# A decoder layer on eight cores: loads in the order of use, a narrow beta weight, W's masked copies on ScalarE, a new plan of each engine's order

## The chip, the cores and the metric

The kernel runs on the 8 cores of one Trainium2 chip. Each core computes 128 of the 256 rows of one of 4 sequences (two cores share a sequence). The metric is the device time in microseconds (us) of the slowest core. Engines are called TensorE (PE in the profile), VectorE (DVE), ScalarE (ACT), GpSimd (POOL) and SyncE (SP, which here only starts DMAs).

## What is computed

Cut to what matters, for x of (4, 256, 256) and a context of (4, 256, 128):

```python
# attention: 16 heads of 16, delta rule, step by step over 256 positions
q, k, v = l2n(x @ Wq) * dh**-0.5, l2n(x @ Wk), silu(x @ Wv)
beta = sigmoid(x @ Wb)                       # one number per position and head
S = S + k_t (beta_t * (v_t - S^T k_t))^T ;  o_t = S^T q_t
x = layernorm(x + rmsnorm(o) @ Wo)
# state space scan over the context, gated by x
u = silu(conv4(in_proj_w @ ctx)) ; dt, B, C = split(x_proj_w @ u)
delta = softplus(dt_proj_w @ dt + dt_proj_b)
state = state * exp(delta * A) + (delta * u) * B_t ;  y_t = state . C_t   # 16 states
x = layernorm(x + (y + D * u) * silu(x))
# mixture of experts: 2 shared and 16 routed experts of 176, top 4
x = layernorm(2 * x + sum_e gate_e * relu(x @ w1_e + b1_e) @ w2_e + ...)
```

## The kernel before

All engines run straight lists of instructions, written out in `decoder_layer` (L296) and put in order by a small planner, `Plan.play` (L109), from the estimated duration of each step, its predecessors, and which of 8 PSUM banks it takes and frees. The steps are named, and the names are used below.

**Start.** SyncE loads `xk` (x transposed and Wk), `const` and `qvb` (Wq, Wv, and Wb with every column repeated 16 times) and then later weights; ScalarE starts the loads of `cx` (context and in_proj), `xproj` and `dtproj`. TensorE computes the projections k, q, b, v (`project`, L614), the conv's input `xe`, and the squared norms `ssk`, `ssq`. VectorE does the conv (`conv`, L1014) and scales k and q (`kn`, `qn`).

**Attention in chunks of 16 positions.** Products P0 to P3 on TensorE (L598) feed VectorE (L1137, L1141), which then solves triangular systems (`solve`, L1061: steps solve0 to solve2, L1070 to L1097). Of the result ScalarE makes `tile_t` (L862), TensorE makes UW0 to UW3 (L663), each W is copied with the mask of its head (`tile_w`, L1147 on VectorE), and then come GQ0 to GQ3 on TensorE (L672, L598) and top0 to top3 on VectorE (L1158). With them the recurrence over the chunks runs: S0 to S14 on TensorE (L609), between them the copies mv0 to mv15 on ScalarE (L906). S(c) needs mv(c), top of its quarter, and W of the next chunk's quarter. O (L609), osq, osum, ors, on and wo (L709) give the output, and ln0, ln1, lnorm the first norm.

**State space scan.** `rows` and `dt` on TensorE (L564, L572), the softplus on ScalarE (L839 to L845) and GpSimd (L504 to L506), `du` on GpSimd (L508). The 16 states go in 8 steps i of 2: decay i on ScalarE (L856), dbu i (L444, on GpSimd for i of 0 to 3, on VectorE for 4 to 7), scan i (L1044) and add i (L1050) on VectorE, sum i on TensorE (L582). Decay i waits for scan i-2. SyncE writes B and C to DRAM and reads them back into all partitions (`bc`).

**Tail.** y_out, gate, yT (L716), the second norm, scores, gates, the hidden layer (L745), its transposes (`turn`, L756) and the output (L767). TensorE also runs matmuls of zeros (L592, `keep_awake`), `FILL[...]` of them ahead of a named step: 9 ahead of k and of wo1, 8 ahead of P0 and dt, 38 ahead of UW0, 26 ahead of yT. They stand in its order like any other instruction.

## Time and profile before

| | |
|---|---|
| time, median of 3 runs (lowest to highest) | 141.72 us (141.26 to 142.17) |
| the profiled execution's own time | 141.84 us |
| its span on the slowest core, core 6 | 139.5 us |
| spans of all cores | 137.4 to 139.5 us |
| granted clock of TensorE, mean of core 6 | 0.836 |
| busy, of core 6's span | PE 78%, PEld 52%, DVE 60%, ACT 36%, POOL 14% |

The page and the rows of the trace are read so: a row of the timeline gives the start, the time, the engine and line, output and inputs by the program's names (`bank` is PSUM; `hst_all` holds the states; `early` is the buffer of the first loads), how many instructions are merged in it, and in brackets how long the engine was idle before it and what ended that idle time; "issue" is a wait for nothing that the profile shows. The time on the core is the span; the metric is 2.3 us longer than it in this execution (141.84 - 139.5).

### The profile page before, as it was taken

What the parts mean: (1) busy time and instruction counts of PE and PEld (TensorE: products, weight loads), DVE (VectorE), ACT (ScalarE), POOL (GpSimd) and SP (SyncE); (2) the same over time, 40 slices, a digit from 0 to 9 for tenths busy, and PEclk for the clock granted to TensorE, in tenths of its full rate; (3) what the DMA queues carried; (4) which work ended last, traced back from release to release, by engine and by line L of the source; (5) the groups of instructions that cost most, each with busy time, mean ns of one, the idle gap of its engine ahead of it and who ended that gap; (6) DMA issues with size and microseconds to landing.
All of it is one profiled execution on the core that took longest, in us unless ns stands there. A gap on an engine that the chain in (4) does not pass through costs nothing. (4 is left out here: it accounts for less than half of the span.)

```text
span 139.5 us, 3726 instructions; the slowest of 8 cores (137.4 to 139.5 us)
## 1 busy us (share of the span) xinstructions
...
## 2 busy tenths in 40 slices
...
PEclk9977999999996595555555559995999999999998
...
DMA packets 8650, 14.24 MB, mean 102 GB/s; under 512 B 641, under 2 KB 6331, under 8 KB 8507
## 3 DMA queue, kind: packets, MB, share of 16 engines
q1 hardware_dynamic: 8203, 13.64, 36.3%
...
## 5 line engine op out<-in xcount | busy, mean ns | idle before, releaser
L592 PE MATMUL bank<-zeros 128*128 128x512 bf16 x110 | 27.1, 400 | 1.4 <-DVE zeros L1248 1.2
L1044 DVE TENSOR_TENSOR_SCAN hst_all<-decay,hst_all 128x1024 f32<-128x1024 f32 x8 | 20.4, 2544 | 1.3 <-POOL hst_all L444 1.2
L592 PEld LDWEIGHTS bank<-zeros 128*128 128x128 bf16 x113 | 11.2, 101 | 14.6 <-issue 2.3
L856 ACT ACTIVATE decay<-delta,neg_a 128x255 f32<-128x255 f32 x32 | 13.6, 495 | 6.2 <-DVE hst_all L1044 4.7
L582 PE MATMUL bank<-hst_all,const 128*128 128x256 f32 x32 | 13.4, 576 | 2.8 <-DVE hst_all L1050 2.8
L745 PE MATMUL bank<-w,x3T 128*128 128x352 f32 x36 | 11.8, 464 | 0.0
L609 PE MATMUL bank<-mv,steps 64*32 64x16 f32 x496 | 9.7, 212 | 2.6 <-ACT mv L906 2.1
L514 POOL TENSOR_SCALAR ln_r<-ln_mv 128x1 f32<-128x1 f32 (+1 forms) x3 | 0.7, 222 | 77.4 <-DVEq L1007 41.3
L767 PE MATMUL bank<-w,hst_all 128*128 128x256 f32 (+1 forms) x50 | 11.6, 381 | 0.1
L582 PEld LDWEIGHTS bank<-hst_all,const 128*128 128x128 f32 x32 | 8.7, 290 | 5.3 <-DVE hst_all L1050 3.6
L444 POOL TENSOR_TENSOR hst_all<-du,bc_b 128x1024 f32<-128x1024 f32 x4 | 11.3, 2853 | 0.1
L609 PEld LDWEIGHTS bank<-mv,steps 64*32 64x32 f32 x496 | 8.1, 146 | 5.9 <-issue 2.9
L767 PEld LDWEIGHTS bank<-w,hst_all 128*128 128x128 f32 (+1 forms) x50 | 9.4, 190 | 2.1 <-ACT hst_all L961 0.4
L626 PE MATMUL bank<-early 128*128 128x256 f32 x32 | 8.6, 416 | 2.2 <-DMA early<-in_xk 2.2
L906 ACT ACTIVATE mv<-bank 128x64 f32<-128x64 f32 x16 | 3.5, 219 | 16.0 <-PE bank L609 12.5
L961 ACT ACTIVATE hst_all<-bank 128x512 f32<-128x512 f32 (+1 forms) x7 | 3.9, 551 | 14.5 <-PE bank L756 14.3
L626 PEld LDWEIGHTS bank<-early 128*128 128x128 f32 x32 | 6.2, 200 | 5.1 <-DMA early<-in_xk 3.1
L598 PE MATMUL bank<-vkp,tile_w 32*32 32x32 f32 x256 | 4.8, 237 | 4.4 <-issue 4.4
L1236 DVE TENSOR_TENSOR bc_b<-bank,early 128x352 f32<-128x352 f32 x9 | 4.7, 523 | 5.6 <-PE bank L745 5.0
L1158 DVE SCALAR_TENSOR_TENSOR steps<-bank,const,steps 128x256 f32<-128x256 f32 x16 | 6.6, 475 | 2.4 <-PE bank L598 2.4
L598 PEld LDWEIGHTS bank<-vkp,tile_w 32*32 32x32 f32 x256 | 4.1, 149 | 7.2 <-issue 7.2
L745 PEld LDWEIGHTS bank<-w,x3T 128*128 128x128 f32 x36 | 6.4, 190 | 2.6
...
## 6 DMA issues: line engine op xcount, KB each, us to landing
...
late<-in_late SPq DMA_DIRECT2D x1, 528.0 KB, 10.9
```

The lines of the kernel that those rows point to most:

```text
L444: return engine.tensor_tensor(h, du[:, :, :].unsqueeze(1).broadcast_to([P, NS, 2, L]), bc_b[:, NS * i:NS * i + NS, :].unsqueeze(2).broadca ...
L582: mm = pe.matmul(o[:, 0:2 * OWN].rearrange("p (e t) -> p e t", e=2), ident, hst[i % NH][:, n, :, L - OWN:L], start=(i == 0 and n == 0), st ...
L592: pe.matmul(bank[IDLE_BANK][:, 0:IDLE_N], zeros[:, 0:P], zeros[:, :], start=True, stop=True)
L598: mm = pe.matmul(o[to:to + TP, at], stationary[r].rearrange("p g n -> p (g n)"), moving[r], start=start, stop=True, skip_group_check=True)
L609: mm = pe.matmul(out_at(half, odd, slice(to, to + TP)), steps[r, odd, place(half, c), kind, :, :].rearrange("p g n -> p (g n)"), mv[r, 2 * ...
L626: mm = pe.matmul(to, w, xT[:, kt, :], start=(kt == 0), stop=(kt == KT - 1))
L745: mm = pe.matmul(o[:, 0:FB], x3T[:, kt, :], w1[:, kt, FB * j:FB * j + FB], start=(kt == 0), stop=(kt == KT - 1))
L767: pe.matmul(o[:, 0:D], hT[r, f, :], w2[r, f, :], start=(f == 0), stop=False)
L856: act.activation(decay[i % 2][:, n, e, 1:L], delta[:, e, 1:L], ACT.Exp, scale=neg_a[:, e, NS * i + n:NS * i + n + 1]).then_inc(s_decay, 1)
L1044: dve.tensor_tensor_scan(h, flat(decay[i % 2][:, :, :, :]), h, 0.0, ALU.mult, ALU.add).then_inc(s_scan, 1)
L1158: note(dve.scalar_tensor_tensor(out=to, in0=o, scalar=state_mask[:, HT * odd + g:HT * odd + g + 1], in1=to, op0=ALU.mult, op1=ALU.add))
L1236: link(dve.tensor_tensor(h, take(key)[:, 0:FB], b1[:, FB * j:FB * j + FB], ALU.add))
```

## The change

1. **Loads.** SyncE starts all of them, in the order xk, wq (Wq alone), const without the identity, cx, wvb (Wv and Wb), xproj, dtproj, the identity, and then as before. ScalarE starts none.
2. **Narrow beta weight.** Wb is loaded as 16 columns; GpSimd repeats each 16 times in SBUF (step `wb`), and TensorE's step b waits for it.
3. **W's masked copies** (UW on VectorE, one instruction of 128x256 each) go to ScalarE, two of 128x128 each. mv no longer waits for them by a semaphore of its own, since they stand ahead of it.
4. **decay waits for delta**, not for du; `neg_a` and `du` are steps of their own.
5. **The plan**: other durations for most steps, loads as predecessors, no preference by stage, and a table LATER that shifts single steps. Code that computes is otherwise the same, and so are the FILL counts.

```diff
-WIDTHS = dict(ident=P, blk=P, eye16=C, mask_p=C, bias=6, head_mask=HT, head_minus=HT, time_mask=2 * HT, state_mask=2 * HT, convw=2 * DC, convb=2,
-              dtb=2, alog=2 * DS, dskip=2, onorm=1, own=2)
+WIDTHS = dict(blk=P, eye16=C, mask_p=C, bias=6, head_mask=HT, head_minus=HT, time_mask=2 * HT, state_mask=2 * HT, convw=2 * DC, convb=2,
+              dtb=2, alog=2 * DS, dskip=2, onorm=1, own=2, ident=P)
 COLS, C_ALL = {}, 0
+WQ, WV, WB = D, D, H
...
-SSM = ("decay", "dbu", "scan", "add", "sum", "bc")
-AHEAD = {"ssm": 0.0, "else": 20.0}
+W_ENGINE = "act"
+LOADS = dict(xk=5.4, wq=.9, const=.5, ctx=.9, wvb=1.0, rest=1.0, late=2.5)
 POOL_DBU = range(0, 4)
+LATER = {
+    ("act", "P1", 0): 4, ("act", "b", 0): 8, ("act", "decay", 2): -0.3, ("act", "decay", 5): -1, ("act", "mv11", 0): -1,
...
-            k = min(open_, key=lambda k: (ways[k][0], -way[k] - AHEAD[stage(k[1])]))
+            k = min(open_, key=lambda k: (ways[k][0] + LATER.get(k, 0.0), -way[k]))
...
+        tw.append(op(W_ENGINE, f"UW{q}", 0, .5, [uw[q], *tw[-1:]]))
+        gq.append(op("pe", f"GQ{q}", 0, 2.1, [tw[q], *gq[-1:]], takes=[f"GQ{q}"], ins=66))
...
+    neg_a = op("act", "neg_a", 0, .5, [tables])
+    kept = op("sp", "rows", 0, .3, [dtlo], lag=3.3)
+    bcs = [op("sp", "bc", j, .9, [kept], lag=4.5) for j in range(NBC)]
...
+    delta = op("pool", "dt", 0, 4.4, [dt])
+    du = op("pool", "du", 0, 1.3, [delta])
...
-            sp.dma_start(const[:, :], const_d).then_inc(s_const, 16)
-            sp.dma_start(qvb[:, :, :], qvb_d.rearrange("(k p) n -> p k n", p=P)).then_inc(s_qvb, 16)
+            sp.dma_start(wq[:, :, :], wq_d.rearrange("(k p) n -> p k n", p=P)).then_inc(s_wq, 16)
+            sp.dma_start(const[:, 0:C_ALL - P], const_d[:, 0:C_ALL - P]).then_inc(s_const, 16)
+            sp.dma_start(cx[:, :], ctx_d).then_inc(s_ctx, 16)
+            sp.dma_start(wvb[:, :, :], wvb_d.rearrange("(k p) n -> p k n", p=P)).then_inc(s_wvb, 16)
+            sp.dma_start(xproj[:, :, :], xproj_d.rearrange("(e p) k -> p e k", p=P)).then_inc(s_xproj, 16)
+            sp.dma_start(dtproj[RTD:RTD + DR, :], dtproj_d).then_inc(s_dtproj, 16)
+            sp.dma_start(const[:, C_ALL - P:C_ALL], const_d[:, C_ALL - P:C_ALL]).then_inc(s_ident, 16)
...
+                pool.nop().then_inc(s_delta, 1)
+
+            def step_inputs():
...
+            pool.wait_ge(s_wvb, 16)
+            pool.tensor_copy(wb.rearrange("p k (h n) -> p k h n", n=DH),
+                             wvb[:, :, D:D + H].unsqueeze(3).broadcast_to([P, KT, H, DH])).then_inc(s_wb, 1)
...
-                    pe.wait_ge(s_qvb, 16)
+                    pe.wait_ge(s_wq if name == "q" else s_wvb, 16)
...
-                    act.wait_ge(s_du, 1)
+                    act.wait_ge(s_delta, 1)
...
+                if name[:2] == "UW":
+                    q = int(name[2])
+                    o = mn(take(f"R{q}")[:, 4 * CQ * DH:6 * CQ * DH])
+                    for g in range(HT):
+                        act.activation(tile_w[:, 2 * CQ * q:2 * CQ * q + 2 * CQ, g, :], o, ACT.Copy,
+                                       scale=head_minus[:, g:g + 1]).then_inc(s_tile_w, 1)
...
-                    act.wait_ge(s_tile_w, c // CQ + 1)
...
-            act.dma_start(cx[:, :], ctx_d).then_inc(s_ctx, 16)
-            act.dma_start(xproj[:, :, :], xproj_d.rearrange("(e p) k -> p e k", p=P)).then_inc(s_xproj, 16)
-            act.dma_start(dtproj[RTD:RTD + DR, :], dtproj_d).then_inc(s_dtproj, 16)
...
-                if name[:2] == "UW":
-                    q = int(name[2])
-                    o = mn(take(f"R{q}")[:, 4 * CQ * DH:6 * CQ * DH])
-                    dve.tensor_tensor(tile_w[:, 2 * CQ * q:2 * CQ * q + 2 * CQ, :, :], o.unsqueeze(2).broadcast_to([P, 2 * CQ, HT, C]),
-                                      head_minus.unsqueeze(1).unsqueeze(3).broadcast_to([P, 2 * CQ, HT, C]), ALU.mult).then_inc(s_tile_w, 1)
...
-    wb = np.repeat(v["L0_attn_Wb"], DH, axis=1)
```

What the new plan does to the orders, at three places. First TensorE (PE) at the start. L626 is the projections (`early` is x and the weights; 4x64 is k or q or b, 16x16 is v), L555 is xe, L635 is ssk and ssq, L598 is the products P, L564 is rows. Before:

```order
L626 MATMUL bank<-early 128x4x64 x4
L555 MATMUL bank<-early 128x256 x2
L626 MATMUL bank<-early 128x4x64 x4
L635 MATMUL bank<-sq_k,const 128x512
L635 MATMUL bank<-sq_q,const 128x512
L626 MATMUL bank<-early 128x4x64 x4
L592 MATMUL bank<-zeros 128x512 x8
L598 MATMUL bank<-ekq,tile_k 32x48 x96
L626 MATMUL bank<-early 128x16x16 x4
L598 MATMUL bank<-ekq,tile_k 32x48 x32
L564 MATMUL bank<-u,xproj 104x256 x2
```

After (lines are 32 or 28 later: L658 projections, L583 xe, L667 norms, L626 products, L592 rows, L620 zeros):

```order
L658 MATMUL bank<-early 128x4x64 x8
L667 MATMUL bank<-sq_k,const 128x512
L667 MATMUL bank<-sq_q,const 128x512
L583 MATMUL bank<-early 128x256 x2
L658 MATMUL bank<-early 128x4x64 x4
L620 MATMUL bank<-zeros 128x512 x8
L626 MATMUL bank<-ekq,tile_k 32x48 x64
L658 MATMUL bank<-early 128x16x16 x4
L626 MATMUL bank<-ekq,tile_k 32x48 x64
L592 MATMUL bank<-u,xproj 104x256 x2
```

xe now stands behind q and both norms, and v between P1 and P2 instead of between P2 and P3.

Second, ScalarE (ACT) from v's activation on. L884 copies from the products, L936 to L938 are rows, L890 is `times` (4 instructions), L839 to L842 begin the softplus. Before:

```order
L876 ACTIVATE v_silu<-bank 128x512
L932 ACT_TABLE_LOAD
L884 ACTIVATE vkp<-bank 128x8x16
L936 ACTIVATE dtlo<-bank 8x256
L937 ACTIVATE rows<-bank,const 32x128
L938 ACTIVATE rows<-bank 32x128
L833 ACTIVATE neg_a<-const 128x32
L834 ACTIVATE neg_a<-neg_a 128x32
L890 ACTIVATE steps<-vkp,const 128x64x16 x4
L839 ACTIVATE delta<-bank,const 128x256
L840 ACTIVATE sp_l<-bank,const 128x256
```

After (L910 is v, L972 to L974 rows, L918 a copy from a product, L873 to L879 the softplus):

```order
L910 ACTIVATE v_silu<-bank 128x512
L968 ACT_TABLE_LOAD
L972 ACTIVATE dtlo<-bank 8x256
L973 ACTIVATE rows<-bank,const 32x128
L974 ACTIVATE rows<-bank 32x128
L918 ACTIVATE vkp<-bank 128x8x16
L867 ACTIVATE neg_a<-const 128x32
L868 ACTIVATE neg_a<-neg_a 128x32
L873 ACTIVATE delta<-bank,const 128x256
L874 ACTIVATE sp_l<-bank,const 128x256
L873 ACTIVATE delta<-bank,const 128x256
```

The softplus now stands ahead of three of the copies and of `times`, which follow it.

Third, VectorE (DVE) from `vt` (L1132) on. L1147 is W's copy, L1044 a scan, L1050 an add, L1158 x8 two tops, L444 a dbu. Before:

```order
L1132 STREAM_TRANSPOSE vkp<-v_silu 128x4x4x2x16
L1147 TENSOR_TENSOR tile_w<-bank,const 128x256 x2
L1044 SCALAR_TENSOR_TENSOR hst_all<-decay,hst_all 128x1024
L1158 SCALAR_TENSOR_TENSOR steps<-bank,const,steps 128x16x16 x8
L1147 TENSOR_TENSOR tile_w<-bank,const 128x256
L1044 SCALAR_TENSOR_TENSOR hst_all<-decay,hst_all 128x1024
L1147 TENSOR_TENSOR tile_w<-bank,const 128x256
L1044 SCALAR_TENSOR_TENSOR hst_all<-decay,hst_all 128x1024
L1158 SCALAR_TENSOR_TENSOR steps<-bank,const,steps 128x16x16 x8
L1050 TENSOR_TENSOR hst_all<-hst_all,bc_c 128x4x128
L1044 SCALAR_TENSOR_TENSOR hst_all<-decay,hst_all 128x1024
L1050 TENSOR_TENSOR hst_all<-hst_all,bc_c 128x4x128
```

After (L1169 vt, L1081 scan, L1087 add, L1190 top, L458 dbu):

```order
L1169 STREAM_TRANSPOSE vkp<-v_silu 128x4x4x2x16
L1081 SCALAR_TENSOR_TENSOR hst_all<-decay,hst_all 128x1024
L1087 TENSOR_TENSOR hst_all<-hst_all,bc_c 128x4x128
L1081 SCALAR_TENSOR_TENSOR hst_all<-decay,hst_all 128x1024
L1087 TENSOR_TENSOR hst_all<-hst_all,bc_c 128x4x128
L1081 SCALAR_TENSOR_TENSOR hst_all<-decay,hst_all 128x1024
L1087 TENSOR_TENSOR hst_all<-hst_all,bc_c 128x4x128
L1190 SCALAR_TENSOR_TENSOR steps<-bank,const,steps 128x16x16 x8
L1081 SCALAR_TENSOR_TENSOR hst_all<-decay,hst_all 128x1024
L1087 TENSOR_TENSOR hst_all<-hst_all,bc_c 128x4x128
L458 TENSOR_TENSOR hst_all<-du,bc_b 128x1024 x2
```

W's four copies are gone, three scans with their adds stand ahead of top0 and top1, and top2 (not shown) comes only behind scan 5.

## Rows read from the trace of the kernel before

**Rows 1.** The chain that ended last, core 6: start us, us, what
```profile
93.11 4.58 PE bank L582 x12
...
97.70 4.53 PE bank L592 x21
...
103.31 0.23 PE bank L716 x2
```

**Rows 2.** The page's slices, TensorE's granted clock in tenths
```profile
PEclk9977999999996595555555559995999999999998
```

**Rows 3.** Timeline of core 6: start us, us, engine, line, operation; [idle before <-releaser]
```profile
7.38 2.76 PE L626 MATMUL bank<-early 128*128 128x256 f32 x8 [2.19 <-DMA early<-in_xk]
...
11.85 1.98 PE L626 MATMUL bank<-early 128*128 128x256 f32 x8
...
12.01 1.00 DVE L1019 TENSOR_SCALAR u<-bank,const 128x256 f32<-128x256 f32 x2 [1.90 <-PE bank L555]
...
13.04 2.69 DVE L1023 SCALAR_TENSOR_TENSOR u<-bank,const,u 128x255 f32<-128x255 f32 x6
...
17.77 0.69 DVE L1122 SCALAR_TENSOR_TENSOR ekq<-two,bank 128x512 f32<-128x512 f32 x1 [0.71 <-ACT two L872]
```

**Rows 4.** The same view of core 0
```profile
5.80 3.78 PE L626 MATMUL bank<-early 128*128 128x256 f32 x8 [0.60 <-DMA early<-in_xk]
```

**Rows 5.** Timeline of core 6 around the products P0 to P3
```profile
19.09 1.09 PE L598 MATMUL bank<-ekq,tile_k 32*32 32x48 f32 x84
...
23.91 0.46 PE L598 MATMUL bank<-ekq,tile_k 32*32 32x48 f32 x23 [2.81 <-issue]
...
27.69 1.09 DVE L1070 STREAM_TRANSPOSE a_own<-at_g 128x512 f32<-128x512 f32 x1
```

**Rows 6.** Timeline of core 6, ScalarE ahead of the softplus, GpSimd behind it
```profile
30.26 4.27 ACT L890 ACTIVATE steps<-vkp,const 128x1024 f32<-128x1024 f32 x4
...
39.19 1.27 POOL L504 TENSOR_TENSOR sp_w<-sp_w,sp_z 128x512 f32<-128x512 f32 x1 [38.37 <-ACT sp_w L845]
```

**Rows 7.** Two source lines: duration ns min/median/max, first and last start
```profile
L444 POOL TENSOR_TENSOR hst_all<-du,bc_b x4: 2352/2355/4349, 44.9 to 53.8; 128x1024 f32<-128x1024 f32 x4
...
L1044 DVE TENSOR_TENSOR_SCAN hst_all<-decay,hst_all x8: 2280/2288/4349, 47.4 to 88.8; 128x1024 f32<-128x1024 f32 x8
```

**Rows 8.** Timeline of core 6 where VectorE and GpSimd work at once
```profile
39.90 1.10 DVE L1096 TENSOR_TENSOR tt<-tt,beta_t 128x512 f32<-128x512 f32 x1
...
40.53 1.61 POOL L505 TENSOR_TENSOR sp_l<-sp_l,sp_w 128x512 f32<-128x512 f32 x1
...
41.04 1.08 DVE L1097 STREAM_TRANSPOSE at_g<-tt 128x512 f32<-128x512 f32 x1
...
47.38 4.35 DVE L1044 TENSOR_TENSOR_SCAN hst_all<-decay,hst_all 128x1024 f32<-128x1024 f32 x1 [1.21 <-POOL hst_all L444]
```

**Rows 9.** VectorE by line, 56.1 to 95.95 us: xcount | busy us, mean ns | idle
```profile
L1050 DVE TENSOR_TENSOR hst_all<-hst_all,bc_c 128x512 f32<-128x512 f32 x8 | 5.2, 675 | 0.5 <-DVE steps L1158 0.3 <-DVE ln_mv L1185 0.2
...
L444 DVE TENSOR_TENSOR hst_all<-du,bc_b 128x1024 f32<-128x1024 f32 x4 | 4.9, 1221 | 0.5 <-PE bank L582 0.5
...
L1158 DVE SCALAR_TENSOR_TENSOR steps<-bank,const,steps 128x256 f32<-128x256 f32 x8 | 3.3, 478 | 1.3 <-PE bank L598 1.3
...
L1147 DVE TENSOR_TENSOR tile_w<-bank,const 128x256 f32<-128x256 f32 x2 | 0.8, 412 | 0.2 <-DVE steps L1158 0.2
```

**Rows 10.** A stretch by window: busy us of each engine, clock, DMA
```profile
56.10:93.66 37.56, 28.13 (x701) 20.34 (x702) 32.92 (x40) 13.88 (x41) 1.35 (x3) 0.63 0.42 97
```

**Rows 11.** Timeline of core 6, the first and the last step of the recurrence
```profile
55.06 0.41 PE L609 MATMUL bank<-mv,steps 64*32 64x16 f32 x16
...
82.05 0.41 PE L609 MATMUL bank<-mv,steps 64*32 64x16 f32 x16
```

**Rows 12.** Timeline of core 6, one decay on ScalarE
```profile
69.31 1.70 ACT L856 ACTIVATE decay<-delta,neg_a 128x255 f32<-128x255 f32 x4 [1.24 <-DVE hst_all L1044]
```

**Rows 13.** Timeline of core 6, the feed-forward part
```profile
115.48 0.55 PE L756 MATMUL bank<-const,bc_b 128*128 128x128 f32 x3 [0.44 <-DVEq L1246]
```

More of the change, by code:

```diff
@@ L246, in work @@
-    dt = op("pe", "dt", 0, 1.0, [dtlo], takes=["dt"], ins=2)
-    dt = op("act", "dt", 0, 4.0, [dt], frees=["dt"])
-    du = op("pool", "dt", 0, 5.0, [dt])
-    zero = op("dve", "zero", 0, .2)
+    loads, last = {}, None
+    for name, us in LOADS.items():
+        last = loads[name] = op("load", name, 0, us, [last])
+    wb = op("pool", "wb", 0, 1.0, [loads["wvb"]])
+    xe = op("pe", "xe", 0, 1.9, [loads["ctx"]], takes=["xe"], ins=4)
+    eye = op("dve", "eye", 0, .4, [loads["const"]])
+    conv = op("dve", "conv", 0, 3.7, [xe], frees=["xe"])
@@ new lines, in work @@
+    lnorm, u, tables, norms = attention(op, eye, conv, loads, wb)
+    rows = op("pe", "rows", 0, 1.1, [u], takes=["xdbl"], ins=4)
+    dtlo = op("act", "rows", 0, 1.1, [rows], frees=["xdbl"])
+    neg_a = op("act", "neg_a", 0, .5, [tables])
+    kept = op("sp", "rows", 0, .3, [dtlo], lag=3.3)
+    bcs = [op("sp", "bc", j, .9, [kept], lag=4.5) for j in range(NBC)]
+    op("sp", "weights", 0, 5.0, [*bcs, ("act", "mv12", 0)])
+    dt = op("pe", "dt", 0, 1.1, [dtlo], takes=["dt"], ins=4)
+    dt = op("act", "dt", 0, 4.7, [dt, tables], frees=["dt"])
@@ L255, in work @@
-        scan[i] = op("dve", "scan", i, 2.35, [decay, dbu[i]])
-        add[i] = op("dve", "add", i, .65, [scan[i]])
-        sums[i] = op("pe", "sum", i, 1.0, [add[i], sums.get(i - 1)], takes=["ysum"] * (i == 0), ins=4)
+        dbu[i] = op("pool" if on_pool else "dve", "dbu", i, 2.85 if on_pool else 1.25, [du, bcs[NS * i // BCS], sums.get(i - NH), dbu.get(i - 1)])
+        scan[i] = op("dve", "scan", i, 2.35, [decay, dbu[i], scan.get(i - 1)])
+        add[i] = op("dve", "add", i, .65, [scan[i], add.get(i - 1)])
```

143 lines of the change are left out of this document (74 added, 69 removed), and 4 rows, old and new, of the table LATER.

## The prediction

> **What bounds the kernel now.** I read the chain of waits first, because it says when the end is decided. Its last common point is the last of the sums on TensorE: 12 fp32 matmuls until 97.7 us, then zeros (the 26 ahead of yT, 4.53 us for 21, so 0.216 each and 5.6 for 26), then yT at 103.2 [rows 1]. Behind yT stand 36.3 us of the 139.5 us span (norm, gates, experts), which the change hardly touches. So the question is when sum 7 ends: 97.5 now. Sum 7 waits for add 7 on VectorE, and the window ahead of that shows why it is late: VectorE is busy 32.92 of 37.56 us [rows 10]. VectorE is thus the bound from 44 to 96 us, and what counts is how early it starts on the scans and what it has to do or to wait for. The granted clock is low, 0.5 (1.2 of 2.4 GHz), through most of this stretch [rows 2], but TensorE is waited for there only at single points.
>
> Then the timeline of the start: VectorE can solve only at 27.69 and scan only at 47.38 [rows 5, 8]. What lies ahead of these two points is what the change moves.
>
> **The change, part by part** (core 6, the slowest).
>
> *Loads.* k starts when xk lands, at 7.38 on core 6 and at 5.80 on core 0, with the same code [rows 3, 4]. Now cx (128 x 512 fp32, 256 KB) no longer goes beside it. The ends are 5.8 (the best of before) and 7.38 (no gain); I take 6.4. An earlier k may run at the low clock, 3.78 us instead of 2.76 [rows 4, 3]; I take 3.3. q follows k directly (1.98), since xe, which fills most of the time from k's end at 10.14 to q's start at 11.85 [rows 3], now stands behind both norms; that needs wq, 256 x 256 fp32 or 256 KB, right behind xk. So q ends near 6.4 + 3.3 + 2.0 - 0.2 = 11.5 instead of 13.8: 2.3 us earlier (0.9 to 3.5). The norms follow as before, so qn ends at 18.46 - 2.3 = 16.2.
>
> *Conv and products.* The conv (12.01 to 15.73, 3.7 us [rows 3]) loses its cover: it stood ahead of kn, and now stands behind qn, 16.2 to 19.9. Behind it come the four products, two instructions of 128 elements each (by L1096's 1.10 for 512 about 0.27 an instruction, an estimate), and beta's transposition, like L1097's 1.08 [rows 8]: 3.2, which gives 23.1. TensorE's side: today it stands 2.81 us inside P2 for nothing that the profile shows ("issue"), up to 23.91 [rows 5], then v (2.0) and P3 follow. It ends 4.8 behind P0's start at 19.09 [rows 5]; I read it as code that is not there yet, so that it goes by the count of instructions and not by the step. With v ahead of P2 most of it lies beside v: P0 at 16.8, wait over at 21.6, P3 at 22.9. So the solve starts at 23.4 instead of 27.69, 4.3 earlier; if the wait ended no earlier than today, at 23.9, P3 would be at 25.2 and the solve at 25.7.
>
> *Beta weight and GpSimd.* The repeat of 512 elements is near the 1.27 us of a tensor_tensor of that size [rows 6], on an idle engine. b needs it only behind xe, near 14, and wvb is 1.4 MB into the loads: free. If wvb landed late it would hold P0 too, behind b in TensorE's order.
>
> *The port of VectorE and GpSimd.* The softplus on ScalarE is moved ahead of `times` (4.27) and ends, by P3's 22.9, rows and dt at 1.1 each (three sums took 4.58 at the lower clock [rows 1]), 8 zeros 1.7 and the softplus itself 4.6 (34.5 to 39.2), at 31.4 instead of 39.2 [rows 6]. GpSimd then works 31.5 to 37, beside the solve, where before it worked beside its tail. Where a scan and a dbu ran at once, each took 4.35 instead of 2.29 and 2.35 [rows 7, 8]: nearly no gain from running both. But L1096 took 1.10 beside two GpSimd instructions, while L505 took 1.61 instead of the 1.27 of L504 [rows 8, 6]. So 3.0 us of two-input work in the solve cost between 0.1 (L1096) and 3.0 (the scan's row) more; I take 1.0, nearer to L1096, the same kind of instruction. The Trainium skill, "SBUF — State Buffer", section "SBUF: two separate sides", says that an instruction of VectorE with two SBUF inputs and one of GpSimd exclude each other for a whole instruction. By that rule, the scan's row agrees (4.35 against 4.64 in a row) and L1096's does not; the solve would pay the 3.0.
>
> So: solve 23.4 + 14.4 (27.69 to 42.12 [rows 5, 8]) + 1.0 = 38.8, vt 39.5; GpSimd's du at 31.5 + 5.7 (39.19 to dbu 0's start at 44.9 [rows 6, 7]) + 1.0 = 38.2, dbu 0 (2.35) 40.5. Scan 0 starts at 40.5, 6.9 earlier than 47.38.
>
> *Three scans ahead of top0.* VectorE now does scans 0 to 2 and adds 0 to 2 first: 3 x 2.29 + 3 x 0.68 = 8.9 [rows 7, 9], beside dbu 1 to 3, 7.05. By the scan's row these add up: 16.0, up to 56.5 (54.1 if dbu 3 gets in only behind scan 2). Tops 0 and 1 take 3.3 [rows 9]: 59.8. Before, they were done at 56.1. So the recurrence starts later than today, at 58.2 instead of 55.06 [rows 11], but two scans and three adds more are done.
>
> *The rest of VectorE.* Its work from 56.1 to the end of add 7 is 32.9 + 0.7 [rows 10, 9]. Off go two scans (4.6), three adds (2.0) and W2 and W3 (0.8) [rows 7, 9]: 26.2. A W on ScalarE is two instructions of 128 elements, about 0.3 each by a decay's 1.70 for four of 255 [rows 12], and lies beside VectorE's scans. Small gaps add 1.0. Waits: 2.7, mostly ln1, whose wo1 stands behind 9 zeros (1.9) and wo0 in TensorE's order. So add 7 ends at 59.8 + 29.9 = 89.7, and sum 7, 1.4 behind it, at 91.1 instead of 97.5: 6.4 us. In the expert part all hidden blocks now go ahead of the first transposes, so a wait of 0.44 for VectorE goes [rows 13]: 0.4.
>
> **Sum:** 6.8 us off. The profiled execution took 141.84 us (span 139.5 and 2.3 around it), 0.12 above the median, 141.72. 141.72 - 6.8 = 134.9, say **135.0 us**.
>
> **The rivals.**
>
> *A. The sum above*, 135.0, give or take: landing 1.0 either way, clock 0.5, the wait in P2 up to 2.3, the port 0.9 less, waits 0 to 4. 131.5 to 138. Chance 0.56.
>
> *B. The port costs little.* L1096's row holds and dbu 3 gets in behind scan 2: 0.9 + 2.4 less, 131.7. Against it: the one scan that met a dbu. 0.12.
>
> *C. The port is exclusive.* The solve pays 3.0 instead of 1.0 and each dbu starts later; 2 more in the solve, 1 more in the scans: 138.0. For it: the scan's row. By the Trainium skill's page "SBUF — State Buffer" this is the case. 0.14.
>
> *D. The recurrence decides.* From S0 to S14 it takes 27.0 us today [rows 11], much of it waiting for VectorE's scans. My sum lets it take 22. If it again takes 27.0, S14 starts at 85.2. Behind S14's end (82.5) stand 15.0 us up to sum 7, of which dbu 7, add 4 and scan 7 (1.2, 0.7 and 2.3 [rows 7, 9]) now go ahead: 10.9. Sum 7 at 85.6 + 10.9 = 96.5, and all but 1.4 of the gain is lost: 140.3. 0.11.
>
> *E. Slower: ScalarE's line holds the recurrence.* Decays 5, 6 and 7 stand right ahead of mv3, mv7 and mv8, and each waits for a scan and then takes 1.7 [rows 12]; top2 and top3 come only behind scan 5. If all three lie on the recurrence, 5.1 more: S14 at 90.3, sum 7 at 101.6, 4.1 later, less 0.4: 145.4. It decides once S14 ends later than 97.5 - 10.9 = 86.6. Against it: each scan waited for is ahead of the step in VectorE's order too, so that the wait is mostly there anyway. 0.07.
>
> **How the numbers follow.** The likeliest is A, 135.0. 131.0 to 140.0 takes in A, B and C and leaves out D and E, 0.18. Over 1% is what a measurement of this kernel can tell from no change (the three runs differ by 0.6%). Faster by over 1% (below 140.3): A, B, C and a little of D, 0.83; within 1%: the rest of D and the edge of E, 0.10; slower 0.07.
>
> **What would show it.** In the profile after: k at 5.8 to 7.4, q directly behind it; the wait for "issue" in P2 under 1 us; the solve's first transposition at 23.4; scan 0 at 40.5, first top at 56.5, S0 at 58; scans 0 to 2 at 3.5 to 4.4 us each instead of 2.3; last sum at 91, yT at 96.8. The solve longer than 16 us speaks for C. S0 to S14 over 25 us speaks for D or E, ScalarE's idle time ahead of mv3, mv7, mv8 for E. It would be wrong altogether if the wait in P2 did not move with the order, or if wvb or wq landed so late that q or b waited for it.

## The result, and the profile after

| | before | after |
|---|---|---|
| median, us | 141.94 (141.26 to 147.11, 4 runs) | 146.39 (145.71 to 146.51, 4 runs) |
| ratio to before | | 1.032, 95% interval 1.0245 to 1.0394 |
| profiled execution, us | 141.84 | 146.51 |
| its spans, fastest and slowest core | 137.4 to 139.5 | 133.5 to 144.3 |

A ratio here and below leaves out executions over 1.5% above the fastest of their kernel, and those in which one half of the chip (cores 0 to 3 or 4 to 7) is over 1% behind the other at a lower clock.

The change makes the kernel 3.2% slower, where 4.7% faster was forecast. The table of cores of the kernel after says at once that two things happened. Four cores are faster than any core of before, the other four much slower, and those four have a lower mean clock:

```profile
core 0: 143.4 us, clock 0.738
core 1: 143.2 us, clock 0.725
core 2: 135.7 us, clock 0.841
core 3: 133.5 us, clock 0.815
core 4: 136.4 us, clock 0.858
core 5: 136.9 us, clock 0.820
core 6: 144.3 us, clock 0.728
core 7: 143.1 us, clock 0.750
```

**The granted clock.** The page's line of the clock on core 6, where [rows 2] of before shows 9s and 5s:

```profile
PEclk9998886688885557855555555688888888888887
```

The 8s are new. In windows of 1 us (window; busy us and instructions of each engine; granted clock, DMA share, GB/s), core 0 shows where they begin, and that the clock is still there late in the kernel:

```profile
8.00:9.00 1.00, 1.00 (x7) 0.87 (x6) 0.00 (x0) 0.51 (x1) 0.00 (x0) 1.00 0.88 188
9.00:10.00 1.00, 1.00 (x5) 0.52 (x3) 0.00 (x0) 0.42 (x1) 0.00 (x0) 0.91 0.79 249
10.00:11.00 1.00, 1.00 (x4) 0.41 (x3) 0.00 (x0) 0.57 (x2) 0.61 (x1) 0.81 1.09 369
120.00:121.00 1.00, 1.00 (x5) 0.52 (x5) 0.75 (x3) 0.00 (x0) 0.00 (x0) 0.81 0.00 0
```

The granted clock is 0.81, neither of the two usual levels (1.2 and 2.4 GHz), from about 10 us on cores 0 and 1 and from 11 us on cores 6 and 7. Core 3 has 1.00 in all four windows. What it costs is seen by the same work on core 6 and on core 3. First core 6 (timeline: start us, us, engine, line, operation), the zeros ahead of yT, yT, and two parts of the experts:

```profile
96.82 7.00 PE L620 MATMUL bank<-zeros 128*128 128x512 bf16 x26
103.65 0.43 PE L750 MATMUL bank<-const,y 128*128 128x128 f32 x2
...
113.11 8.84 PE L779 MATMUL bank<-w,x3T 128*128 128x352 f32 x24
...
125.97 6.48 PE L801 MATMUL bank<-w,hst_all 128*128 128x256 f32 x24
```

The same on core 3:

```profile
92.27 5.78 PE L620 MATMUL bank<-zeros 128*128 128x512 bf16 x26
97.88 0.38 PE L750 MATMUL bank<-const,y 128*128 128x128 f32 x2
...
106.63 7.34 PE L779 MATMUL bank<-w,x3T 128*128 128x352 f32 x24
...
117.38 5.34 PE L801 MATMUL bank<-w,hst_all 128*128 128x256 f32 x24
```

The zeros and the two parts of the experts are each 1.20 to 1.21 times as long on core 6. Behind yT stand 35.6 us on core 3 (133.5 - 97.88) and 40.65 on core 6, so 5.0 of the 10.8 us between them lie there, 1.2 in the zeros ahead of yT, and the other 4.6 ahead of those.

**Core 3, where the clock did not fall**, comes near the forecast. It is the fastest of the eight, though, and the only one whose first scan starts before 43 us. VectorE's timeline (solve, scans, first top), where [rows 5, 8] answer of before:

```profile
22.80 1.08 DVE L1107 STREAM_TRANSPOSE a_own<-at_g 128x512 f32<-128x512 f32 x1
...
28.08 1.99 DVE L1120 TENSOR_TENSOR two<-a_own,tt 128x512 f32<-128x512 f32 x2
...
31.55 3.50 DVE L1120 TENSOR_TENSOR two<-tt,a_own 128x512 f32<-128x512 f32 x2
...
36.52 1.67 DVE L1133 TENSOR_TENSOR tt<-tt,beta_t 128x512 f32<-128x512 f32 x1
...
40.52 4.35 DVE L1081 TENSOR_TENSOR_SCAN hst_all<-decay,hst_all 128x1024 f32<-128x1024 f32 x1 [0.65 <-POOL hst_all L458]
44.98 2.59 DVE L1087 TENSOR_TENSOR hst_all<-hst_all,bc_c 128x512 f32<-128x512 f32 x1
47.49 4.43 DVE L1081 TENSOR_TENSOR_SCAN hst_all<-decay,hst_all 128x1024 f32<-128x1024 f32 x1
...
52.64 2.28 DVE L1081 TENSOR_TENSOR_SCAN hst_all<-decay,hst_all 128x1024 f32<-128x1024 f32 x1
...
55.63 1.65 DVE L1190 SCALAR_TENSOR_TENSOR steps<-bank,const,steps 128x256 f32<-128x256 f32 x4
```

Its TensorE, with the start of k, the start of the products and their wait:

```profile
4.99 3.95 PE L658 MATMUL bank<-early 128*128 128x256 f32 x16
...
15.06 1.56 PE L626 MATMUL bank<-ekq,tile_k 32*32 32x48 f32 x128
...
21.00 1.22 PE L626 MATMUL bank<-ekq,tile_k 32*32 32x48 f32 x96 [1.98 <-issue]
```

The zeros end at 5.2, and k and q (16 matmuls in 3.95 us) follow without a gap at the full clock; before, k alone took 3.78 on core 0 [rows 4]. On seven of the eight cores k and q together take 3.7 to 4.4 us (begun between 4.99 and 6.52). The wait in P2 is still there, and ends 5.9 us behind the start of P0 instead of the 4.8 of [rows 5]. On six other cores it ends 5.7 to 7.1 behind (core 7 has none), and on all seven others the first scan starts only at 43.1 to 44.4.

### The profile page after: what moved, and what is told of

It is laid out like the page before. It is cut to its first block, busy times and chain, and to the rows that moved or that the text cites. A ratio compares the mean times of both kernels' runs of the same rounds, so it can differ in the third digit from the quotient of the medians.

```text
span 144.3 us, 3735 instructions; the slowest of 8 cores (133.5 to 144.3 us)
## 1 busy us (share of the span) xinstructions
PE 120.1 (83%) x1596; PEld 78.0 (54%) x1596; DVE 88.3 (61%) x158; ACT 52.9 (37%) x114; POOL 21.6 (15%) x20
## 4 chain that ended last, share of the span: by engine, by line
PE 54%; DVE 27%; issue 7%; POOL 6%; ACT 3%; POOLq 0%; DVEq 0%; ACTq 0%
PE bank L620 16%; DVE hst_all L1081 15%; PE bank L801 9%; PE bank L779 9%; PE bank L658 6%; DVE steps L1190 4%; DVE hst_all L458 3%; PE bank L626 3%; PE bank L790 2%; PE bank L743 2%; POOL hst_all L458 2%; POOL sp_l L524 1%; PE bank L592 1%; PE bank L667 1%; DVE hst_all L1087 1%
## 5 line engine op out<-in xcount | busy, mean ns | idle before, releaser
L620 PE MATMUL bank<-zeros 128*128 128x512 bf16 x113 | 33.9, 466 | 1.2 <-DVE zeros L1280 1.2
L1081 DVE TENSOR_TENSOR_SCAN hst_all<-decay,hst_all 128x1024 f32<-128x1024 f32 x8 | 22.4, 2811 | 2.6 <-POOL hst_all L458 2.0
L620 PEld LDWEIGHTS bank<-zeros 128*128 128x128 bf16 x113 | 12.8, 115 | 19.4 <-issue 17.9
L890 ACT ACTIVATE decay<-delta,neg_a 128x255 f32<-128x255 f32 x32 | 13.6, 495 | 10.7 <-DVE hst_all L1081 10.7
L801 PE MATMUL bank<-w,hst_all 128*128 128x256 f32 (+1 forms) x50 | 13.8, 439 | 0.0
L779 PE MATMUL bank<-w,x3T 128*128 128x352 f32 x36 | 13.4, 538 | 0.0
L801 PEld LDWEIGHTS bank<-w,hst_all 128*128 128x128 f32 (+1 forms) x50 | 10.8, 222 | 2.1 <-ACT hst_all L998 0.3
L458 POOL TENSOR_TENSOR hst_all<-du,bc_b 128x1024 f32<-128x1024 f32 x4 | 11.7, 2963 | 0.1
L779 PEld LDWEIGHTS bank<-w,x3T 128*128 128x128 f32 x36 | 7.8, 222 | 4.7 <-issue 0.3
L998 ACT ACTIVATE hst_all<-bank 128x512 f32<-128x512 f32 (+1 forms) x7 | 3.9, 551 | 17.3 <-PE bank L790 16.8
L658 PE MATMUL bank<-early 128*128 128x256 f32 x32 | 9.1, 440 | 0.0
L658 PEld LDWEIGHTS bank<-early 128*128 128x128 f32 x32 | 7.2, 226 | 1.6 <-DMA early<-in_xk 0.4
L1087 DVE TENSOR_TENSOR hst_all<-hst_all,bc_c 128x512 f32<-128x512 f32 x8 | 7.3, 923 | 0.8 <-DVE ln_mv L1217 0.2
L1190 DVE SCALAR_TENSOR_TENSOR steps<-bank,const,steps 128x256 f32<-128x256 f32 x16 | 6.6, 474 | 0.2 <-DVE steps L1190 0.2
L626 PE MATMUL bank<-ekq,tile_k 32*32 32x48 f32 x256 | 4.4, 233 | 2.2 <-issue 2.2
## 6 DMA issues: line engine op xcount, KB each, us to landing
w<-in_w SPq DMA_DIRECT2D x1, 1664.0 KB, 16.8
```

The source lines that it names most:

```text
L458: return engine.tensor_tensor(h, du[:, :, :].unsqueeze(1).broadcast_to([P, NS, 2, L]), bc_b[:, NS * i:NS * i + NS, :].unsqueeze(2).broadca ...
L620: pe.matmul(bank[IDLE_BANK][:, 0:IDLE_N], zeros[:, 0:P], zeros[:, :], start=True, stop=True)
L626: mm = pe.matmul(o[to:to + TP, at], stationary[r].rearrange("p g n -> p (g n)"), moving[r], start=start, stop=True, skip_group_check=True)
L658: mm = pe.matmul(to, w, xT[:, kt, :], start=(kt == 0), stop=(kt == KT - 1))
L779: mm = pe.matmul(o[:, 0:FB], x3T[:, kt, :], w1[:, kt, FB * j:FB * j + FB], start=(kt == 0), stop=(kt == KT - 1))
L801: pe.matmul(o[:, 0:D], hT[r, f, :], w2[r, f, :], start=(f == 0), stop=False)
```

## The experiments

Each ran beside the kernel before on one chip; the three chips used have before at 143.01, 143.59 (142.65 for the second group there) and 143.27 us. "At 0.81" means that at least two cores of an execution have a mean clock under 0.77; such a core is some 7 us behind the others. It comes and goes from one execution to the next, so it is counted per execution.

### What lowers the clock

**e1**, no zeros ahead of k:

```diff
-FILL = {("k", 0): 9, ("P0", 0): 8, ...
+FILL = {("P0", 0): 8, ...
```

> The changed kernel without the 9 matmuls of zeros ahead of k. Theory 1 (the start trips it: on every core k and q now run at once, back to back behind the zeros, and within 3 us pairs of cores fall to a granted clock of 0.81 and stay there): fewer or no cores at 0.81, k slower by up to 2 us at the low clock, slowest core 135.5 to 138 us of span, time 138 to 140. Theory 2 (the GpSimd copy of beta's weight, at 10 us, or the rest of the new plan trips it): still 0.81 on pairs of cores, 145 to 147.

139.98 us (139.38 to 141.56), ratio 0.976 (0.971 to 0.982), 0 of 6 executions at 0.81. k and q take 5.8 to 6.7 us together; the 1.9 to 2.9 more lie in k, as on core 0 before, where k took 3.78 [rows 4]. From core 0:

```profile
5.66 5.76 PE L658 MATMUL bank<-early 128*128 128x256 f32 x16 [5.66 <-DMA early<-in_xk]
```

So nine idle matmuls of zeros decide over 6 us: taking them out costs about 2 us of k and turns 1.032 into 0.976 (the two were measured on different occasions; in e5 below the change keeps the full clock in half of its executions). P2 waits here too:

```profile
24.44 1.82 PE L626 MATMUL bank<-ekq,tile_k 32*32 32x48 f32 x80 [2.83 <-issue]
```

**e2**, the loads as before: on SyncE xk, the constants in two parts, wq, wvb; on ScalarE the context, xproj, dtproj. Zeros, orders and copy as in the change:

```diff
             sp.dma_start(xk[:, :, :], ...)
-            sp.dma_start(wq[:, :, :], ...)
             sp.dma_start(const[:, 0:C_ALL - P], ...)
-            sp.dma_start(cx[:, :], ctx_d)
+            sp.dma_start(const[:, C_ALL - P:C_ALL], ...)
+            sp.dma_start(wq[:, :, :], ...)
             sp.dma_start(wvb[:, :, :], ...)
...
+            act.dma_start(cx[:, :], ctx_d)
```

> The changed kernel with the loads of before: cx, xproj and dtproj started by ScalarE, const ahead of wq and wvb. Theory 1: k starts later and at different times on the cores and waits for its weights, so no core at 0.81; the clock of the fast cores everywhere; about 139 to 141. Theory 2 (the plan from the products on): 0.81 on pairs as in the changed kernel, 145 to 147.

139.8 us (139.0 to 140.79), ratio 0.978 (0.971 to 0.985), 0 of 4 at 0.81. Here k starts at 7.5 to 7.9 on four cores and q waits 1.0 to 2.2 us for wq on three others: no row of cores that run k and q densely. That nine zeros alone do not do it, four executions only suggest: e3, next, had 0 of 4 too, and that was chance. More weight has the kernel before, which has nine zeros as well and was at 0.81 by this mark in none of 33 executions.

**e3**, beta's weight repeated in memory (240 KB more), no copy on GpSimd, and **e12**, the same kernel again on another chip:

```diff
-            pool.wait_ge(s_wvb, 16)
-            pool.tensor_copy(wb..., wvb[:, :, D:D + H]...broadcast...)
...
-        "wvb": beside(wv, v["L0_attn_Wb"]),
+        "wvb": beside(wv, np.repeat(v["L0_attn_Wb"], DH, axis=1)),
```

> The changed kernel with Wb repeated 16 times in memory, as before: no GpSimd copy at 10 us, 240 KB more in the loads. Theory 2 in its first form (the copy trips it): no core at 0.81, 138 to 140. Theory 1: no difference from the changed kernel, 145 to 147, pairs of cores at 0.81.

> The changed kernel with beta's weight repeated in memory and no copy on GpSimd, once more, beside kernels that have the same start. On another chip 0 of 4 executions were at 0.81; with the copy added back 5 of 6 were. Theory G (the copy tips it): none here either, 139 to 141. Theory S (the start alone, by chance of how the cores fall together): a third or more of the executions at 0.81, 145 to 147.

e3: 139.65 us (139.01 to 140.56), ratio 0.977, 0 of 4 at 0.81. e12: 2 of 5 at 0.81 (146.74, 146.85), the others 139.79 to 140.54, ratio 0.982 (0.977 to 0.987).

**e6**, e3 with the copy added back, into a buffer that nobody reads:

```diff
+            pool.wait_ge(s_wvb, 16)
+            pool.tensor_copy(wb_copy..., wvb[:, :, D:2 * D]...[:, :, :, 0:1].broadcast...)
```

> The changed kernel with beta's weight repeated in memory, which by itself gave 139.65 with no core at 0.81, and now with GpSimd's copy of 512 elements added back at its old place, behind the landing of v's weight, into a buffer that nobody reads. Theory G (the copy on GpSimd at about 10 us, beside q and the norms, is what tips the clock): pairs at 0.81 again, 145 to 147. Theory S with a margin (the number of cores that run k and q at the full clock at once decides, and the copy does nothing): as without the copy, 139 to 140.5, or 0.81 in those executions only in which six or more cores run k and q in under 4.5 us together.

5 of 6 at 0.81 (145.72 to 147.15), one at 141.0. With e3 alone this had looked as if GpSimd's copy tipped the clock. e12 has no copy and shows it in 2 of 5, and e7 below in 8 of 12. The copy is not needed; whether it makes it likelier these few executions do not tell.

**e4**, W's copies back on VectorE, in the order that the planner gives for that (the diff is cut to its first line):

```diff
-W_ENGINE = "act"
+W_ENGINE = "dve"
```

> The changed kernel with W's masked copies on VectorE again, in the order that the planner gives for that. If moving them to ScalarE matters as I had it (off VectorE, beside its scans): 1 to 2 us slower than the changed kernel on cores at the full clock (spans 135 to 139); if it is hidden, within 0.5 us. On the 0.81 both theories expect no difference: 145 to 149.

148.5 us (147.53 to 149.08), 6 of 6 at 0.81, in the profiled execution on cores 4 to 7. So ScalarE's new work isn't its cause. The cores with the full clock have spans of 137.8 to 139.5 us, against 135.6 to 137.7 in e3 on the same chip, and over all executions their median is 137.9 against 136.3: W on VectorE, with the order that goes with it, costs 1.6 to 2 us.

**e5**, the changed kernel once more, unchanged, on another chip.

> The changed kernel once more, beside the others on the same chip, as their yardstick. Theory S (nine zeros, k and q follow each other without a gap at the full clock on most of the cores, and the granted clock then falls to 0.81 on pairs of cores for the rest of the kernel): at least four cores at a mean clock under 0.77, time 145 to 147. Theory C (it was a property of that one chip): no core under 0.77 here, time about 139.5, as with the variants whose cores kept the full clock (139.65 to 139.98).

3 of 6 at 0.81 (145.67, 145.78, 146.94), the others 138.24, 138.56 and 139.35: ratio 0.9705 (0.964 to 0.977). So where the clock holds, the change is 3% faster, and not 4.7%. Within these six executions the low clock costs 7 us (145.78 against 138.56, the medians). Neither theory held as put: it is no property of one chip, but it isn't certain in an execution either.

**e7**, the kernel before with the new loads and q moved behind k, nothing else:

```diff
 PLAN = work()
+PLAN.order["pe"].remove(("q", 0))
+PLAN.order["pe"].insert(PLAN.order["pe"].index(("k", 0)) + 1, ("q", 0))
```

> The kernel before with two things of the change alone: the loads in the new order on SyncE (q's weight behind xk, then the constants, the context, and v's and the wide beta weight), and q moved right behind k on TensorE, xe behind q. Theory S: zeros, k, q and xe follow each other at the full clock, so pairs of cores go to 0.81 and the time rises from 143 to 146 to 150 though nothing behind the start is changed. If the 0.81 needs what else the change does (the orders of the other engines, the copy): no core under 0.77 and 141 to 143, the start about 1.5 us earlier.

8 of 12 at 0.81 (147.62 to 148.67), the others 142.76 to 143.8, ratio 0.9999 (0.995 to 1.005). This is the mirror of e1 and e2: the start alone, put on the kernel before, brings the low clock in most executions. Which of its two parts is needed, e7 does not take apart. Where the clock holds, the early start brings nothing: P0 starts 1.4 to 4.6 us earlier on seven cores, but its wait in P2 has grown to 3.2 to 5.4 us and ends at 22.7 to 24.3 us, where it ended at 22.9 to 24.7 before.

All kernels with nine zeros and q's weight loaded right behind xk (the change, e3 to e7, e9, e12): 30 of 47 executions at 0.81. Those with no or four zeros (e1, e8, e10, e13, e14): 0 of 22. e2: 0 of 4. The cores concerned are always pairs, 0 and 1, 2 and 3, 4 and 5 or 6 and 7, one to three of them. The mark of 0.77 counts only what lasts nearly the whole kernel. The kernel before, in 33 executions beside these, showed less of the same twice (146.67 us, cores 0 to 3 at 0.77 to 0.79; 145.88 us, cores 2 and 3 at 0.80), and so may one of e13 without any zeros (138.09 us, cores 6 and 7 at 0.83 and 2.5 us behind the slowest other core); none of the three has a trace.

### TensorE's wait for code

**e8**, no zeros, and w1's three loads (3.2 MB) behind the broadcasts of the scan's rows:

```diff
-            for j in range(3):
-                sp.dma_start(w1[:, :, c_], ...)
...
                 sp.dma_start(bc_c[:, n:n + BCS, :], ...)
+                if j == NBC - 1:
+                    for k in range(3):
+                        sp.dma_start(w1[:, :, c_], ...)
```

> The changed kernel without the nine zeros (139.98, no core at 0.81), and with the three loads of w1, 3.2 MB, issued behind the eight broadcasts of the scan's rows instead of at the start. Theory F (the wait for nothing in P2, 1.7 to 2.8 us, is code that is fetched beside the weights' loads, and ends only as these get out of the way): the wait goes down to under 1 us, the solve starts 2 to 3 us earlier, time 137 to 138.5. Theory N (the wait goes by the count of instructions alone): the same 1.7 to 2.8, time 140 give or take 0.7. Loads now in flight beside the scans might cost: if scans become slower than 2.8 us, 141.

137.23 us (137.07 to 138.03), ratio 0.961 (0.957 to 0.967), 0 of 4 at 0.81. Two stretches show why. First core 0 of e5, the change as it is: GB/s in slices of 1 us from 0 to 40, and the end of the wait in P2:

```profile
GB/s 0 27 274 364 150 109 155 249 216 258 285 338 268 289 348 308 313 279 304 333 313 287 72 42 0 0 0 16 39 2 0 201 296 61 78 84 233 324 406 295
```

```profile
14.86 1.56 PE L626 MATMUL bank<-ekq,tile_k 32*32 32x48 f32 x128
...
22.30 2.15 PE L626 MATMUL bank<-ekq,tile_k 32*32 32x48 f32 x96 [3.48 <-issue]
```

The same of e8, core 0:

```profile
GB/s 0 0 84 322 297 130 259 233 254 303 302 114 6 0 0 0 0 0 0 16 0 0 0 16 0 0 41 0 66 127 74 160 111 71 66 75 214 343 321 295
```

```profile
18.01 1.56 PE L627 MATMUL bank<-ekq,tile_k 32*32 32x48 f32 x128
19.50 1.99 PE L659 MATMUL bank<-early 128*128 128x256 f32 x8
21.42 1.87 PE L627 MATMUL bank<-ekq,tile_k 32*32 32x48 f32 x128
```

In the change the loads run until 22, and the wait ends at 22.30, though P0 had started at 14.86. With the loads gone by 12 the products run straight through, on every core. It is not the missing zeros that do this, as e1 has none either, has w1 in its old place, and waits 2.83 us on the same core. P0 starts 3.15 us later here, for want of zeros, and the solve still starts earlier (23.87 against 25.02). The blips of 16 GB/s in the quiet stretch are of the size of one 16 KB transfer; the page of after lists a queue of its own for instructions, with 12 packets of together 0.20 MB.

That the wait is for code can be read from this queue. In windows of 0.25 us, the view of the DMAs has one packet of the instruction queue at 22.0 us on core 0 of e1, where the wait ends at 24.44; one at 19.75 on core 0 of e5, where it ends at 22.30; one at 18.5 on core 3 of the change, where it ends at 21.00. For twenty waits of this kind in P2, GQ1 and UW3, in seven kernels, the packet comes 2.2 to 2.9 us ahead of the end, and each of these waits begins inside a step, where the kernel waits for no semaphore.

**e9**, e8 with the nine zeros back.

> The changed kernel with one edit: w1's three loads behind the broadcasts of the scan's rows. The nine zeros ahead of k are kept. Theory of two separate causes: the start is as in the change, so in a good part of the executions (3 of 6 and 5 of 6 in the last ones with this start) pairs of cores are at 0.81, 143 to 145; in the others the wait in P2 is gone and k and q take 3.7 us instead of 5.9, which gives 135 to 136.5, under the 137.2 without zeros. If the loads in flight were part of what tips the clock (more data moving beside a dense TensorE), no execution shows 0.81.

2 of 4 at 0.81 (142.55, 143.95), the others 136.37 and 136.75. The two causes are separate. w1's loads are not what tips the clock; the other early loads are still in flight at 9 to 11 us, and no run takes them away. Where the clock holds, the loads out of the way are worth 2.0 us (138.56 to 136.56) and the fast start 0.7 (137.23 to 136.56); so few executions do not tell the 0.7 from nothing.

**e11**, the kernel before with w1 behind the broadcasts, the same edit.

> The kernel before with w1's three loads behind the broadcasts, and nothing else. Theory F: its wait of 2.81 us in P2 was for code held up by the weights' loads, so it shrinks to under 1 us, the solve starts about 2 us earlier and the time falls by 1.5 to 2.5 us. Theory N: the wait stays and the time is the same within 0.7 us.

146.99 us (145.5 to 147.86), ratio 1.027 (1.018 to 1.036): slower, against both theories. Core 2 of the kernel before, and then of e11 (L598, L599 in P2 and GQ1, L663, L664 in UW3):

```profile
24.30 0.45 PE L598 MATMUL bank<-ekq,tile_k 32*32 32x48 f32 x23 [3.01 <-issue]
...
52.48 0.59 PE L598 MATMUL bank<-vkp,tile_w 32*32 32x32 f32 x27 [2.45 <-issue]
...
56.16 0.90 PE L663 MATMUL bank<-vkp,tile_k 32*32 32x32 f32 x50 [1.56 <-issue]
```

```profile
24.14 0.45 PE L599 MATMUL bank<-ekq,tile_k 32*32 32x48 f32 x23 [1.86 <-issue]
...
57.55 0.58 PE L599 MATMUL bank<-vkp,tile_w 32*32 32x32 f32 x26 [7.27 <-issue]
...
63.92 0.90 PE L664 MATMUL bank<-vkp,tile_k 32*32 32x32 f32 x50 [4.25 <-issue]
```

P2's wait fell from 3.01 to 1.86, but bulk loads were now in flight from 44 to 65 us, w1 the last of them, and the wait in GQ1 became 7.27 us, right ahead of the recurrence. Over all cores GQ1 waits 2.3 to 7.3 us instead of 1.3 to 5.2, and the next wait, in UW3, 4.3 to 6.4 instead of none to 2.1. The wait moved with the loads: the code that is fetched beside them comes late, wherever that is. In e8 GQ1 waits 1.6 us at most.

**e15**, the kernel before with w1 behind step 13 of the recurrence:

```diff
             def load_weights():
                 sp.wait_ge(s_mv, 13)
+                for j in range(3):
+                    sp.dma_start(w1[:, :, c_], ...)
                 sp.dma_start(b1[:, :], ...)
```

> The kernel before with w1's three loads behind step 13 of the recurrence, and nothing else. Behind the broadcasts they made it 4 us slower (146.99), with 7.27 us of waiting in GQ1 on the slowest core. Theory F: that wait goes to under 1 us, P2's is at most the 1.9 that was left then, instead of 3.0, and the time is 140 to 141.5, 1 to 2.5 below the kernel before. Theory N: GQ1's 2.45 us and P2's 3.01 of before stay, time within 0.7 of before.

140.38 us (140.02 to 143.21), ratio 0.983 (0.973 to 0.994). The loads that cost 4 us behind the broadcasts give 2.4 here: nearly the same code and the same number of bytes, only the time of the loads differs. The waits do not vanish, though (core 2):

```profile
22.34 0.45 PE L597 MATMUL bank<-ekq,tile_k 32*32 32x48 f32 x23 [1.78 <-issue]
...
50.73 0.58 PE L597 MATMUL bank<-vkp,tile_w 32*32 32x32 f32 x27 [3.75 <-issue]
```

So each theory holds for one wait. P2's is 1.4 to 2.0 us on all cores, as F has it, and ends 3.5 to 4.0 behind the start of P0 (3.5 to 4.2 in e11), where it ended 3.5 to 5.6 behind in the kernel before: that much belongs to the place in the code, as the prediction had it. GQ1's, 1.8 to 3.8 us, is as in the kernel before, as N has it; the broadcasts are in flight up to about 50, so it may be theirs. About 1 of the 2.4 us is P2's; where the rest comes from is not shown.

### The port of VectorE and GpSimd

**e10**, e8 with dbu 1 to 3 on VectorE, each right ahead of its scan:

```diff
+POOL_DBU = range(0, 1)
+for _i in range(1, 4):
+    PLAN.order["pool"].remove(("dbu", _i))
+    PLAN.order["dve"].insert(PLAN.order["dve"].index(("scan", _i)), ("dbu", _i))
```

> The changed kernel without the nine zeros and with w1 late (137.23), and now dbu 1 to 3 on VectorE, each right ahead of its scan, instead of on GpSimd; nothing else moves. There scans 0 and 1 and add 0 took 4.36, 4.43 and 2.59 us beside GpSimd's dbu, instead of 2.29, 2.29 and 0.69. Theory C (the two engines exclude each other for SBUF): a dbu costs VectorE 1.1 to 1.2 us of its own but saves it 6.1 us of lengthened work against 3.5 added, so the first top starts 2.5 to 3 us earlier and the time is 134.5 to 135. Theory B (the port costs little): VectorE only has 3.5 us more to do, 140 to 141.

135.41 us (134.79 to 136.71), ratio 0.950 (0.942 to 0.959), 0 of 4 at 0.81. Core 4 of it:

```profile
40.33 2.29 DVE L1086 TENSOR_TENSOR_SCAN hst_all<-decay,hst_all 128x1024 f32<-128x1024 f32 x1 [0.65 <-POOL hst_all L462]
42.73 0.69 DVE L1092 TENSOR_TENSOR hst_all<-hst_all,bc_c 128x512 f32<-128x512 f32 x1
43.33 1.22 DVE L462 TENSOR_TENSOR hst_all<-du,bc_b 128x1024 f32<-128x1024 f32 x1
44.59 2.29 DVE L1086 TENSOR_TENSOR_SCAN hst_all<-decay,hst_all 128x1024 f32<-128x1024 f32 x1
...
51.85 1.65 DVE L1195 SCALAR_TENSOR_TENSOR steps<-bank,const,steps 128x256 f32<-128x256 f32 x4
```

From the first scan to the first top VectorE takes 11.5 us instead of 15.1 on the same core of e8, with 2.4 us more work of its own (dbu 1 and 2; dbu 3 comes behind top1): scans 0 and 1 are 2.29 instead of 4.36 and 4.43, add 0 is 0.69 instead of 2.59. So three dbu on GpSimd took 6.1 us of VectorE's time, 2.0 each, where one that meets nothing lasts 2.35 [rows 7] and VectorE needs 1.22 for it. The time is 0.4 above theory C's range; GQ1 now waits 2.4 to 6.2 us, and on core 5 the first top stands for it. By the Trainium skill, "SBUF — State Buffer", section "SBUF: two separate sides", the shared pair of ports is locked for a whole instruction; these rows agree.

**e13**, e10 with w1 behind step 13, as in e15, and **e14**, that with four zeros ahead of k.

> The changed kernel without the nine zeros, dbu 1 to 3 on VectorE (as in the run at 135.41), and w1's three loads now with the last weights, behind step 13 of the recurrence (about 68 us), instead of behind the broadcasts. There GQ1 waited 2.4 to 6.2 us for nothing that the profile shows, while w1 was in flight, and on the slowest core the first top stood 1.76 us for it. Theory F (code is fetched behind the bulk loads): waits over 1 us are gone from 14 to 60 us, the first top starts about 1.8 us earlier on such a core, time 133 to 134.3. Theory N (the place in the code decides): GQ1 keeps its 2.4 us or more and the time stays at 135.4. If 6.6 MB in one go behind 68 us are too much, TensorE waits for w1 at the hidden layer (about 104 us) or for code behind 70, 136 or more.

> The same kernel with four zeros ahead of k instead of none (the change has nine). Theory S as a matter of degree: k and q at the full clock on fewer cores or for less long, so that no or fewer executions than half show 0.81 on a pair; those without it are as fast as with none or up to 1 us faster (k alone took 3.8 instead of 1.9 us at the low clock, but part of that lies beside the loads). If any zeros that bring the full clock into k do it: half of the executions at 0.81 again, 139 to 142.

e13: 135.32 us (135.05 to 138.09), ratio 0.947 (0.940 to 0.954). GQ1 waits no longer (0.6 or less on each core). TensorE stands idle ahead of S0 instead (core 0, with VectorE's top0 between):

```profile
51.45 1.65 DVE L1193 SCALAR_TENSOR_TENSOR steps<-bank,const,steps 128x256 f32<-128x256 f32 x4
...
53.26 0.41 PE L640 MATMUL bank<-mv,steps 64*32 64x16 f32 x16 [4.80 <-issue]
```

The view calls these 4.80 us "issue", 3.2 to 4.8 on all cores, but they are no wait for code. S0 needs top0, and starts 0.16 us behind its end (51.45 + 1.65), as it does on core 3 of the change (55.63 + 1.65, S0 at 57.45, 2.73 of idle time that the view calls the same); and the last packet of the instruction queue ahead of it, at 46.25, is 7 us old. So the waits for code of over 1 us are gone up to here, as theory F has it, and yet its 133 to 134.3 us did not come: the time is as in e10 (two chips, ratios 0.950 and 0.947). Why, no run shows. e14: 135.05 us (134.7 to 135.8), ratio 0.947 (0.940 to 0.953), 0 of 4 at 0.81. Four zeros are over before xk lands; k and q take 5.5 to 6.5 us as without any, and neither the 0.81 nor a gain comes. e10, e13 and e14 beat both kernels, by 5% and 8%.

## Why the prediction was wrong

**The step that failed** is the clock at the start. The prediction wrote "An earlier k may run at the low clock, 3.78 us instead of 2.76; I take 3.3" and gave the clock "0.5" us in rival A. It took the granted clock to be one of two levels, and a fast start to be a gain alone. e1 and e7 show the opposite, and e2 fits them: nine zeros, k and q following each other on most cores bring 0.81 in 30 of 47 executions, mostly for the rest of the kernel. The price is some 7 us (145.67 to 146.94 against 138.24 to 139.35 in e5), more than the whole forecast gain of 6.8, and no rival had it. The Trainium skill, "TensorE: Matmul & The Clock Gate", Part 1, tells of a limiter that takes a die to 13/16 of the clock (0.8125) once a third core of it runs dense matmuls. The level agrees with the 0.81 here. That it takes the whole die does not (in the change cores 2 and 3, and 4 and 5, kept the full clock beside their neighbours), and whether it needs a third core no run shows by itself. Nor did the rule come true in the kernel before, where all eight cores run the dense experts, core 6 with a clock of 9 in tenths nearly throughout [rows 2]. Still, it spoke against a denser start on all cores and should have been a rival.

**The wait in P2** was the second miss: "I read it as code that is not there yet, so that it goes by the count of instructions and not by the step", 4.8 behind P0's start. It ended 5.7 to 7.1 behind, and up to 7.6 in e5, mostly at 21.0 to 24, about when the loads of w1 were over. The 4.8 was one core's; the eight cores of before have 3.5 to 5.6. The count of instructions is a part of it (3.5 to 4.2 with w1 out of the way, e11 and e15), the rest went with w1's loads. e8 takes these away and the wait with them. The prediction had this bound ("if the wait ended no earlier than today") and priced it 2.3; e9 against e5 measures 2.0.

**The port** in the solve: 1.0 was taken, between 0.1 and 3.0. Core 3 shows 1.5 more in L1120 (3.50 against 1.99) and 0.6 in L1133 (1.67 against 1.10): 2.1, half way to the 3.0 of case C. The other cores have 0.5 to 2.6. For the scans C's rule holds, as e10 shows. A part was made good: scans and adds 0 to 2 took 15.1 instead of 16.0, as only two scans and an add met a dbu.

**What held.** k, with q directly behind it: yes, and from 4.99 on some cores, earlier than the 5.8 taken as the best case. The copy for beta is hidden (0.61 us at 10 us). On core 3: solve 22.80 (23.4 forecast), scan 0 at 40.52 (40.5), first top 55.63 (56.5), yT 97.88 (96.8), 35.6 behind yT (35.9). That its early times fit is partly luck: P0 starts 1.7 us earlier than forecast (15.06 against 16.8) and the wait ends 1.1 later behind it. On the other cores at the full clock, where k starts later or the wait is longer, solve starts at 24.5 to 25.8, scan 0 at 43.1 to 44.0 and yT at 100.1 to 101.3, up to 4.5 later than forecast. W on ScalarE takes load off VectorE as said, by e4 1.6 to 2 us. Neither D nor E came: the recurrence takes 22.7 us on core 3 (57.45 to 80.12, 22 forecast) and does not hold the end, and the slower outcome came by another way than E's. With both misses out, e9's two executions at the full clock are at 136.56, 0.957 of before beside them, against a forecast of 0.953.

Open stays what exactly tips the clock in one execution and not in the next, and why a pair and not a die. The count of cores that ran k and q in under 4.5 us does not decide alone: seven did in the profiled execution of the change, at 0.81, but seven did in that of e6, too, with no core at 0.81.
